# A gated compressor moved into the signature product and to GpSimd, with the table rows picked one score block later

### What does this kernel compute?

```python
xn = layernorm(x)
# attention of layer 0
p = exp(log_softmax(xn)); attn = softmax(-kl(p, log p)); s = attn @ xn
# feed-forward of layer 0 (64 tiles in 8 clusters, 32 compressor columns)
tile_idx = argmax of calibrated scores xf @ sigs.T, first the cluster, then the tile in it
h    = gelu(xf @ compress_w1 + compress_b1)          # exact gelu, 32 columns
comp = tanh(h @ compress_w2 + compress_b2)           # 2 columns
hh   = relu(einsum('ni,nig->ng', comp, spline_w1[tile_idx]) + spline_b1[tile_idx])
mag  = einsum('ng,ngo->no', hh, spline_w2[tile_idx]) + spline_b2[tile_idx]
y    = layernorm(xf + mag * directions[tile_idx] * output_scale) * norm_gamma + norm_beta
x    = x + s * silu(y)
# layer 1: retention with 16 heads, and 8 experts of capacity 80, on the new x
```

### What was edited?

The compressor's first layer becomes 32 more columns of the signature product, so its result lies token by token in `sc`; VectorE adds the bias, and one Gelu on ScalarE replaces four. The second layer becomes a product and a tree of sums on GpSimd, behind the fp16 splits. The products `hidden` and `component` and their banks are gone. `pick_rows` moves on TensorE from behind `scores(0, 1)` to behind `scores(1, 0)`; on ScalarE the copies of the picked rows move behind the exponentials of block (1, 0).

```diff
-            6: ["sc0", "sc2", "h0_0", "h0_2", "comp"] + [f"pick{i}" for i in range(0, NT // 2, 2)]
+            6: ["sc0", "sc2"] + [f"pick{i}" for i in range(0, NT // 2, 2)]
...
 # GpSimd, after the splits
+            pool.wait_ge(htok_ready, 1)
+            pool.wait_ge(ffn_in, 16 * 10)
+            link(pool.tensor_tensor(comp_terms, bc(h_tok.unsqueeze(2), [P, NT, 2, COMP]),
+                                    bc(cw2[:, :, :].rearrange("p k o -> p o k").unsqueeze(1), [P, NT, 2, COMP]), ALU.mult))
+            for w in (16, 8, 4, 2):
+                link(pool.tensor_tensor(comp_terms[:, :, :, 0:w], comp_terms[:, :, :, 0:w], comp_terms[:, :, :, w:2 * w], ALU.add))
+            link(pool.tensor_tensor(comp[:, :, :], comp_terms[:, :, :, 0], comp_terms[:, :, :, 1], ALU.add))
+            pool.tensor_tensor(comp[:, :, :], comp[:, :, :], bc(cb2[:, :].unsqueeze(1), [P, NT, 2]), ALU.add).then_inc(comp_summed, 1)
...
 # ScalarE
-            act.wait_ge(hidden_in, 16 * 2)
-            hidden_gelu0(0)
-            hidden_gelu0(1)
+            act.wait_ge(hbias_ready, 1)
+            act.activation(h_tok, sc[:, :, NSC:NSC + COMP], ACT.Gelu).then_inc(htok_ready, 1)
             probability_copy(0)
             probability_copy(1)
-            hidden_gelu0(2)
-            hidden_gelu0(3)
...
-            moved(act, "comp")
+            act.wait_ge(comp_summed, 1)
             cflat = comp[:, :, :].rearrange("p a b -> p (a b)")
             act.activation(cflat, cflat, ACT.Tanh).then_inc(comp_ready, 1)
+            attention_copy(1)
+            attention_exps(1, 0)
             for i in range(8):
                 filled(act, f"pick{i}")
...
             act.activation(nexp[:, :], negent[:, :], ACT.Exp, scale=-1.0).then_inc(nexp_ready, 1)
-            attention_copy(1)
-            attention_exps(1, 0)
             attention_exps(1, 1)
             ffn_silu(0)
...
 # TensorE
-                    ins = pe.matmul(ob[:, P * i:P * i + NSC], xnT[:, P * t:P * t + P], sigT[:, :], start=True, stop=True)
+                    ins = pe.matmul(ob[:, P * i:P * i + NSC + COMP], xnT[:, P * t:P * t + P], sigT[:, :], start=True, stop=True)
...
-            hidden(0)
-            hidden(1)
             probabilities(0)
             probabilities(1)
-            hidden(2)
-            hidden(3)
             moved(pe, "pT1")
             scores(0, 0)
...
-            scores(0, 1, two_components)
-            pick_rows()
+            scores(0, 1)
             values(0, 1)
             moved(pe, "pT3")
             scores(1, 0)
+            pick_rows()
             scores(1, 1)
...
 # VectorE
+            dve.tensor_tensor(sc[:, :, NSC:NSC + COMP], sc[:, :, NSC:NSC + COMP], bc(cb1[:, :].unsqueeze(1), [P, NT, COMP]), ALU.add)\
+                .then_inc(hbias_ready, 1)
             calibrate(0)
...
-            filled(dve, "comp")
-            dve.tensor_tensor(comp[:, :, :], psum("comp")[:, 0:2 * NT].rearrange("p (a b) -> p a b", b=2),
-                              bc(cb2[:, :].unsqueeze(1), [P, NT, 2]), ALU.add).then_inc(bank_emptied[6], 1)
```

More of the change, by code:

```diff
@@ L107, in kernel_program @@
         ratio = sb("ratio", [P, NT])
-        sig = sb("sig", [NTILES, 3, D])
-        sigT = sb("sigT", [P, NSC])
+        sigT = sb("sigT", [P, NSC + COMP])
         clsum = sb("clsum", [P, 2 * NCL])
-        sc = sb("sc", [P, NT, NSC])
+        sc = sb("sc", [P, NT, NSC + COMP])
         knots = sb("knots", [P, NKNOT])
@@ L114, in kernel_program @@
         temp = sb("temp", [P, 2])
-        cw1 = sb("cw1", [P, COMP])
-        cb1 = sb("cb1", [COMP, 1])
-        cw2 = sb("cw2", [COMP, 2])
+        cb1 = sb("cb1", [P, COMP])
+        cw2 = sb("cw2", [P, COMP, 2])
         cb2 = sb("cb2", [P, 2])
         hT_room = sb("hT_room", [P, N])
-        hT = hT_room[0:COMP, :]
+        comp_terms = hT_room[:, 0:NT * 2 * COMP].rearrange("p (t o k) -> p t o k", t=NT, o=2)
         comp = sb("comp", [P, NT, 2])
@@ L139, in kernel_program @@
         spl = sb("spl", [P, 2, NT, GRID])
+        h_tok = spl[:, :, :, :].rearrange("p a t g -> p (a t g)").rearrange("p (t k) -> p t k", t=NT)
         y = sb("y", [P, NT, D])
+        sig = y[0:NTILES, 0:3, :]
         xn2 = sb("xn2", [P, NT, D])
@@ L225, in kernel_program @@
         sigT_ready = sem("sigT_ready")
+        hbias_ready = sem("hbias_ready")
+        htok_ready = sem("htok_ready")
+        comp_summed = sem("comp_summed")
         comp_ready = sem("comp_ready")
@@ L263, in kernel_program @@
         turns = {
-            0: ["xnT0", "xnT2", "oneT0", "oneT2"] + [f"S1.{h}.{j}" for h in range(2) for j in (2, 6)] + ["xn2T0", "xn2T2", "QT0", "vrep0.1", "vrep0.3", "b1T", "QT1", "vrep1.1", "vrep1.3",
[1 row of a table added]
                 "QT2", "vrep2.1", "vrep2.3", "QT3", "eo0", "eo1", "vrep3.1", "vrep3.3", "eo2", "eo3"],
-            1: ["xnT1", "xnT3", "pT0", "pT2", "wT", "oneT1", "oneT3"] + [f"S1.{h}.{j}" for h in range(2) for j in (3, 7)] + ["xn2T1", "xn2T3", "KT0", "KT1", "vtok3", "KT2",
[1 row of a table added]
                 "xgT0", "h0", "h2", "KT3", "h4", "h6", "s2_1"],
-            6: ["sc0", "sc2", "h0_0", "h0_2", "comp"] + [f"pick{i}" for i in range(0, NT // 2, 2)]
+            6: ["sc0", "sc2"] + [f"pick{i}" for i in range(0, NT // 2, 2)]
                + ["ktok1.1", "vrep0.0", "vrep0.2", "cum", "vrep1.0", "vrep1.2", "idxT0", "idx", "vrep2.0", "vrep2.2", "xgT1", "h1", "h3", "gn0",
                   "vrep3.0", "vrep3.2", "h5", "h7", "s2_0"],
-            7: ["sigT", "sc1", "sc3", "h0_1", "h0_3"] + [f"pick{i}" for i in range(1, NT // 2, 2)]
+            7: ["sigT", "sc1", "sc3"] + [f"pick{i}" for i in range(1, NT // 2, 2)]
                + ["vtok0", "ktok1.0", "tot", "y0", "vtok2", "idxT1", "y1", "y2", "y3"],
@@ L320, in _ @@
             sp.dma_start(cst[:, iw:], consts[:, iw:]).then_inc(consts_in, 16)
-            for dst, src in ((cw2[:, :], L0_ffn_compress_w2), (cb2[:, :], L0_ffn_compress_b2.partition_broadcast(P)),
+            for dst, src in ((cw2[:, :, :], L0_ffn_compress_w2.partition_broadcast(P)), (cb2[:, :], L0_ffn_compress_b2.partition_broadcast(P)),
                              (oscale[:, :], L0_ffn_output_scale.partition_broadcast(P)),
@@ L451, in _ @@
             act.dma_start(knots[:, :], L0_ffn_knot_values.partition_broadcast(P)).then_inc(temp_in, 16)
-            act.dma_start(cw1[:, :], L0_ffn_compress_w1).then_inc(hidden_in, 16)
-            act.dma_start(cb1[:, :], L0_ffn_compress_b1.unsqueeze(1)).then_inc(hidden_in, 16)
+            act.dma_start(sigT[:, NSC:NSC + COMP], L0_ffn_compress_w1).then_inc(hidden_in, 16)
+            act.dma_start(cb1[:, :], L0_ffn_compress_b1.partition_broadcast(P)).then_inc(hidden_in, 16)
             act.preload_act_table(ACT.Exp)
@@ L463, in _ @@
                 filled(act, f"sc{q}")
-                act.activation(sc[:, QT * q:QT * q + QT, :], psum(f"sc{q}")[:, :].rearrange("p (a b) -> p a b", a=QT)[:, :, 0:NSC],
+                act.activation(sc[:, QT * q:QT * q + QT, :], psum(f"sc{q}")[:, :].rearrange("p (a b) -> p a b", a=QT)[:, :, 0:NSC + COMP],
                                ACT.Copy).then_inc(bank_emptied[turn[f"sc{q}"][0]], 1)
@@ L477, in _ @@
             act.wait_ge(nlse_ready, 1)
[L479 to L482, removed]
             def probability_copy(q):
@@ L658, in _ @@
                     pe.wait_ge(sigT_ready, 1)
+                    pe.wait_ge(hidden_in, 16 * 2)
                 if q:
@@ L664, in probabilities, with scores @@
                 transposes(f"pT{q}", [prob[:, QT * q + i, :] for i in range(QT)])
[L666 to L678, removed]
+            def scores(b, h):
                 for j in range(TB):
@@ L693, in scores @@
                         done(pe.matmul(ob[:, :], xn_lo[:, keys], p_hi[:, queries], start=False, stop=True), name)
-                    if between:
-                        between(j)
             def values(b, h):
@@ L721, in pick_rows @@
                     done(ins, name)
-            pe.wait_ge(hidden_in, 16 * 2)
-            hidden(0)
-            hidden(1)
             probabilities(0)
             probabilities(1)
-            hidden(2)
-            hidden(3)
             moved(pe, "pT1")
@@ L737, in _ @@
             pe.wait_ge(ffn_in, 16 * 10)
-            def two_components(j):
-                component(2 * j)
-                component(2 * j + 1)
-            scores(0, 1, two_components)
-            pick_rows()
+            scores(0, 1)
             values(0, 1)
@@ L1096, in first_max @@
                 return dve.tensor_tensor(out8, r3(4), bc(row16[:, 0, :].unsqueeze(2), [P, NT, 8]), ALU.is_equal)
+            dve.wait_ge(hidden_in, 16 * 2)
+            for q in quarters:
+                moved(dve, f"sc{q}")
+            dve.tensor_tensor(sc[:, :, NSC:NSC + COMP], sc[:, :, NSC:NSC + COMP], bc(cb1[:, :].unsqueeze(1), [P, NT, COMP]), ALU.add)\
+                .then_inc(hbias_ready, 1)
             calibrate(0)
```

### What does the profiler show before the change?

One profiled execution on the slowest core, in us unless ns is written; L12 is line 12 of the kernel. 1 busy time (PEld: TensorE's weight loads), 2 busy tenths in 40 slices (PEclk: granted clock), 3 DMA queues, 4 the chain that ended last, 5 costly groups with the idle time before them and its releaser, 6 DMA issues.

```text
span 231.5 us, 6124 instructions
## 1 busy us (share of the span) xinstructions
PE 189.4 (82%) x2594; PEld 154.7 (67%) x2594; DVE 160.9 (69%) x454; ACT 93.3 (40%) x162; POOL 66.1 (29%) x74
## 2 busy tenths in 40 slices
PE   0288989999999999439699879898979769999742
PEld 0187324965798479439578758784869649999741
DVE  3785799897879647995878795992720767737175
ACT  2252987345342992135338044123603295313100
POOL 2348481900000595442530000001740002504210
PEclk9999999999999999958979997999999999999975
DMA  5849800000000019011110000000110000000246
GB/s 128 296 111 282 261 0 0 4 0 3 0 0 4 0 29 333 3 45 45 48 45 6 3 0 0 6 3 0 34 31 3 3 0 8 24 6 16 67 132 181
DMA packets 16314, 12.51 MB, mean 54 GB/s; under 512 B 2480, under 2 KB 13776, under 8 KB 16160
## 3 DMA queue, kind: packets, MB, share of 16 engines
q1 hardware_dynamic: 15216, 11.42, 16.4%
q0 software_dynamic: 512, 0.66, 1.1%
q10 hardware_dynamic: 560, 0.05, 0.2%
HBM read 8.65 MB, written 3.47 MB: 52 GB/s over the span
## 4 chain that ended last, share of the span: by engine, by line
PE 56%; DVE 22%; ACT 6%; POOL 6%; issue 6%; DMA 2%; SPq 0%; DVEq 0%; POOLq 0%; ACTq 0%
PE bank L814 7%; PE bank L706 6%; PE bank L853 5%; PE bank L830 5%; PE bank L924 3%; PE bank L651 3%; PE bank L801 3%; PE bank L640 3%; PE bank L686 3%; DMA x<-in_L_attn_x 2%; PE bank L916 2%; POOL rstd L383 2%; PE bank L808 2%; PE bank L720 2%; PE bank L851 2%
## 5 line engine op out<-in xcount | busy, mean ns | idle before, releaser
L706 PE MATMUL bank<-xn,ebuf 128*128 128x129 f32 x256 | 31.6, 287 | 6.7 <-ACT s L509 6.7
L706 PEld LDWEIGHTS bank<-xn,ebuf 128*128 128x128 f32 x256 | 31.1, 202 | 7.3 <-ACT s L509 6.9
L502 ACT ACTIVATE ebuf<-bank,nlse 128x512 f32<-128x512 f32 x32 | 21.2, 687 | 6.9 <-PE bank L693 5.0
L814 PE MATMUL bank<-sc,cst 128*128 128x128 f32 x128 | 19.1, 302 | 2.0 <-DVE cal_a L1234 2.0
L434 POOL DMA_INDIRECT ebuf<-rows_xn,idx_load x8 | 7.5, 940 | 45.5 <-DVE idx_store L1310 43.4
L814 PEld LDWEIGHTS bank<-sc,cst 128*128 128x128 f32 x128 | 16.9, 207 | 3.4 <-DVE cal_a L1234 2.2
L441 POOL DMA_INDIRECT rows_g<-ebuf,idx_store x8 | 7.5, 935 | 35.1 <-ACT ebuf L593 33.3
L382 POOL TENSOR_SCALAR veps<-mv 128x4 f32<-128x4 f32 (+1 forms) x10 | 2.9, 292 | 49.7 <-DVE mv L1017 44.1
L560 ACT ACTIVATE oneT_room<-bank 128x512 f32<-128x512 f32 x4 | 2.4, 599 | 30.1 <-PE bank L853 30.1
L640 PE MATMUL bank<-cst,xn 128*128 128x128 f32 x36 | 7.4, 349 | 8.1 <-DVE xn L1023 5.0
L575 ACT ACTIVATE pT<-bank,cst 128x512 f32<-128x512 f32 x16 | 9.7, 687 | 6.1 <-PE bank L808 6.1
(11 more groups left out here) (231 smaller groups left out, 474.9 us busy)
## 6 DMA issues: line engine op xcount, KB each, us to landing
w<-in_L_ffn_w SPq DMA_DIRECT2D x1, 2048.0 KB, 8.5
cst<-in_consts SPq DMA_DIRECT2D x1, 1092.5 KB, 8.4
x<-in_L_attn_x SPq DMA_DIRECT2D x4, 256.0 KB, 5.8
rows_g<-zeros SPq DMA_DIRECT2D x1, 1024.0 KB, 12.4
rows_xn<-xn SPq DMA_DIRECT2D x4, 256.0 KB, 2.3
picked_room<-rows_g SPq DMA_DIRECT2D x4, 256.0 KB, 3.6
out<-x SPq DMA_DIRECT2D x3, 256.0 KB, 2.3
b2r<-in_L_ffn_b SPq DMA_DIRECT2D x1, 320.0 KB, 3.3
```

Of the source, the lines that this page charges most:

```text
L502: act.activation(ebuf[:, half % 2, j, :], psum(f"S{b}.{h}.{j}")[:, :], ACT.Exp, bias=nlse[:, TB * b + j:TB * b + j + 1], scale=1.0 / PSCAL ...
L706: ins = pe.matmul(ob[:, 0:D + 1], ebuf[:, half % 2, j, P * i:P * i + P], xn[:, TB * b + j, :], start=(j == 0), stop=(j == TB - 1))
L814: ins = pe.matmul(ob[:, P * c:P * c + P], K("repeat")[:, P * c:P * c + P], vtok[:, QT * (q % 2) + i, :], start=True, stop=True)
```

### How fast was the old version?

| what | before |
|---|---|
| time, median of 3 | 233.65 us |
| profiled execution | 233.77 us, span 231.5 us |
| TensorE matmul busy | 189.4 us (82%) |
| VectorE busy | 160.9 us (69%) |
| ScalarE busy | 93.3 us (40%) |
| GpSimd busy | 66.1 us (29%) |
| chain that ended last, by engine | TensorE 56%, VectorE 22%, ScalarE 6%, GpSimd 6%, issue 6% |

### What did the forecast say?

The table chain, set by when the spline starts, was taken to bound layer 0. A loss of 12.9 us less a gain of 4.8 us added 8.1 us to 233.65 us, about 241.8 us; predicted 241.5 us, range 236.5 to 245.5 us.

### Faster or slower?

Change in run time: +3.4%.

The changed kernel takes 241.8 us, the median of four runs (239.69 to 244.24), against 233.55 us before, now the median of four as well (232.42 to 239.91): ratio 1.034, 95% interval 1.024 to 1.044, slower. The longest run on either side, 239.91 us before and 244.24 us after, counts as a slow one and is left out of the ratio; the profiled execution after the change is the one of 244.24 us.

A forecast was written before the change was run, and what follows sets the result against it.

The forecast's parts named there:

- The chain behind the spline: Layer 0, from the spline to the normalization on ScalarE: runs without slack and keeps its length of 32.7 us.
- The gain ahead of the picks: TensorE ends the second score block about 4.8 us earlier: 1.4 us from fewer Gelus, 3.4 us without component products.
- the 0.85 us that had been estimated: Second score block: period per exponential without the component products, two banks in turn; eight save 3.4 us.
- GpSimd's sums for the second compressor layer: GpSimd's work for the second compressor layer in layer 0 was thought to fit before Tanh is needed.
- The loss: Picks stand behind 7.4 us of value products and 5.5 us of exponentials, 12.9 us; less 4.8 us, 8.1 us later.
- The way to the other side: TensorE idle time absorbs later picks, table chain's tail shortens: 4.8 us gained, about 229 us; chance 0.07 for over 2% faster.

### Why was the prediction right?

**The main cause.** The kernel became slower because the rows of the table are picked later, and the spline, the feed-forward's normalization, the Silu and the residual all hang on the picks. The spline starts at 74.66 us in place of 67.30 us. With the change whole but the picks between the value products of block (0, 1) and the next score block, the spline starts at 67.41 us and the kernel takes 233.0 us, 1.007 of the kernel before. With the picks alone moved in the kernel before, the spline starts at 79.61 us and the kernel takes 245.1 us, 1.061 of before.

**The chain behind the spline has no slack.** It was forecast that this chain keeps its length and only shifts. From the spline to the first normalization of layer 1 it took 32.71 us before, 32.66 us after the change, 32.64 us with the picks between, and 32.65 us with the picks alone moved. No engine gives anything back there, and TensorE, which comes earlier, only waits longer for ScalarE: 16.7 us in place of 6.75 us ahead of its last value tiles.

**The gain ahead of the picks** was put at 4.8 us (1.4 us from the Gelus, 3.4 us from the small products between the score tiles) and was 5.3 us: TensorE was through with the second score block at 52.74 us in place of 58.06 us. Its parts lay otherwise. The score block alone gave 4.2 us (from 47.79 to 58.06 us before, from 46.64 to 52.74 us after), since the period between its exponentials, 1.28 us before, fell to 0.80 us, a little under the 0.85 us that had been estimated. Ahead of it ScalarE loaded its table for the exponentials 4.15 us earlier (26.84 us in place of 30.99 us), but the value products of the first block began only 2.5 us earlier. Without the compressor's first products TensorE waited 4.93 us for ScalarE ahead of the first score block, and the granted clock of the next 4 us was 0.52, where it had been 1.00; the prediction had no term for this. Then TensorE stood 1.04 us behind ScalarE, which waited for VectorE's selected gates before it emptied a bank. GpSimd's sums for the second compressor layer were done at 52.42 us, ahead of the Tanh at 53.52 us, as was forecast.

**The loss** was put at 12.9 us, from 7.4 us of value products and 5.5 us of exponentials, and was 12.7 us (from 52.74 to 65.45 us, where the first transpose of the picks starts). So the picks and the spline come 7.4 us later, where 8.1 us was forecast. The time rose by 8.2 us, from 233.55 to 241.8 us, against a forecast of 241.5 us. Part of this agreement is luck. The shift explains about 7 us at most: at the end of layer 0 it is 6.8 us (122.90 - 116.06). It also varies with the execution: in the two variants that only add products behind the picks, and are the same program up to there, the spline starts at 73.32 and 73.45 us, 6.0 and 6.2 us later than before. The rest of the rise lies in layer 1, which was not changed. It took 115.4 us in the profile before and 119.4 us in the profiled execution after, the longest of the four, which has a stretch at a granted clock of 0.74, and between 113.5 and 117.1 us in the other variants. How much of it belongs to the change, and how much is the chance of when TensorE's clock falls, was not settled. The same is open where the picks stood early: with them between the value products and the next score block, and with them put back and the wait filled, layer 0 ended 0.4 and 1.3 us earlier than before, yet the kernels took 1.007 and 1.018 of before.

**The way to the other side**, in which TensorE's gain comes through at about 229 us, did not happen. Where TensorE's own waits at the end of layer 0 were filled with work that nobody reads, its last 32 value products fell from 5.48 to 3.85 us, yet the kernel still took 237.65 us, 1.032 of before, with the spline at 73.45 us.

**What the prediction did not see** is the next limit. With less in front of them, the picks can no longer stand where they stood: TensorE ends the score block at 52.7 us and VectorE has the one-hot rows only at 58.9 us (56.7 us before). With the picks put back there, TensorE waited 6.73 us, the granted clock fell to 0.50, the pick products took 10.66 us in place of 6.07 us, and the kernel took 239.8 us, 1.031 of before. With six products that nobody reads in this wait the pick products were back at 6.07 us, the spline started at 66.58 us and the kernel took 234.4 us against 233.7 us before. The Trainium skill, in "TensorE: Matmul & The Clock Gate", Part 1, says that "the default state is throttled, and activity releases the throttle"; these two runs agree, 10.66 us against 6.07 us for the same products. So the move of the picks does avoid a wait. It goes one score block too far: directly behind the value products there was no wait left to avoid.

### What carries over to other kernels?

Price a move in one engine's program by the start of the longest chain that hangs on the moved work, not by the idle time that the move closes on that engine; here a spline 7.4 us later ended the layer 6.8 us later, and one 12.3 us later ended it 12.7 us later. When a change takes work off an engine, look up when the next input is ready: the freed time turns into a wait, and on TensorE a wait of 6.7 us was followed by products at a granted clock of 0.50. The place to look for is right behind the independent work that ends when the input arrives, and no later.

### What did the runs show of the hardware?

TensorE ran the wider signature products faster. The timeline of TensorE before, and then after the change:

```profile
17.68 1.06 PE L640 MATMUL bank<-cst,xn 128*128 128x128 f32 x4
19.82 3.66 PE L651 MATMUL bank<-sigT,xnT 128*128 128x72 f32 x16 [1.08 <-ACT sc L464]
```

```profile
17.28 0.60 PE L643 MATMUL bank<-cst,xn 128*128 128x128 f32 x4
19.07 2.00 PE L654 MATMUL bank<-sigT,xnT 128*128 128x104 f32 x16 [1.19 <-ACT sc L475]
```

Sixteen instructions with 104 columns took 2.00 us, and with 72 columns 3.66 us; the kernel before with the picks alone moved again showed 3.66 us. The transposes ahead of them, the same in both, took 0.60 and 1.06 us. That looks like two levels of the clock, but the profile's granted clock reads 1.00 in both stretches and does not show it; why the rate rose earlier was not isolated. ScalarE finished the score copies behind these products 2.3 us earlier than before (0.45 us of that was there from the start), so that they gave about as much as the Gelus, which made up the rest of the 4.15 us at the table load.

VectorE became slower where GpSimd took the second compressor layer. The calibration's compare on VectorE, before and then after, and GpSimd's product beside it after:

```profile
43.85 1.51 DVE L1079 TENSOR_TENSOR cal_a<-small,cst 128x1024 f32<-128x1024 f32 x1
```

```profile
44.13 3.33 DVE L1059 TENSOR_TENSOR cal_a<-small,cst 128x1024 f32<-128x1024 f32 x1
...
43.98 2.40 POOL L416 TENSOR_TENSOR hT_room<-spl,cw 128x1024 f32<-128x1024 f32 x1
```

The compare took 1.51 us before and 3.33 us with GpSimd's product of 2.40 us at the same time. The Trainium skill, in "GPSIMD Engine Reference", section 1, says that GpSimd shares its interfaces to SBUF with VectorE, in contention with VectorE's instructions that have two SBUF inputs; this instruction has two, and the rows agree. The compare takes 3.33 us in all six kernels that have this product on GpSimd and 1.51 us in the two that do not, and in the six it ends 1.07 to 1.09 us after the product does. That is 1.8 of the 2.2 us by which the one-hot rows come later, for which nobody waits in the changed kernel. These kernels differ in more than the product, and no run moved it alone.
